# ScalarE instead of VectorE copies the next group's turned tokens into the queries' layout

## The chip, the core and the metric

The kernel runs on one core of a Trainium2 chip. The metric is the device time in microseconds (us) of one execution; the kernel before took 451.93 us in the median of three runs (451.66 to 452.38). One execution of it was also recorded by the hardware profiler, and every row below comes from that one.

## The reference, cut to what matters

Inputs are 32 images of 16 x 16 tokens with 64 channels. The layer is window attention with a local convolution, then a mixture of experts:

```
x = x + conv_attention(layernorm_over_channels(x))   # q, k, v: 1x1 convs to 8 heads of 32
    # per 8x8 window and head: dots = q k^T * scale; attn = softmax(dots); out = attn v
    # out += 3x3 conv of v (+ bias); then a 1x1 conv back to 64 channels
t = tokens of x
t = t + experts(layernorm(t))   # gate: 8 logits, top 2, softmax of the two;
                                # each expert: 64 -> 256, gelu, -> 64
```

The kernel folds the weights of q and k into one matrix per head, so that the scores of a window are tokens x (matrix x tokens). The plain tokens, turned so that channels lie on the partitions, therefore stand in for the queries.

## The kernel before, in words

The 8192 tokens are 64 tiles of 128, worked on in 16 groups of four tiles. A loop `body(g)`, written out once per engine, goes over the groups; I call one turn a pass, numbered by g, and its four quarters slots 0 to 3 (`u` in the code), one for each tile. Each engine has its own queue and works it off strictly in the written order; semaphores, waited on by count, tie the queues together. The order of the work is that of the program text. From about 310 us on a second part follows, in which the experts work on gathered rows; none of the changed lines runs there.

In pass g, tile by tile: TensorE makes the scores of tile u (L1509) and, mixed with them, the attended values of the tile of the pass before (L1512), and turns probabilities (L1551). VectorE takes the maximum of the scores (L1202), subtracts it (L1205), and for the tile before sums the exponentials (L1210) and inverts the sums (L1213). ScalarE makes the exponentials (L833) and copies turned probabilities (L821) and values (L793) out of PSUM. GpSimd normalises the probabilities (L672), normalises tokens two groups ahead (L547 to L554), does a part of the second layer norm (L576 to L599) and, from pass 8 on, sends rows to memory (L642).

For the next group (`nxt`, g + 1), pass g also prepares scores:

- slot 1: TensorE turns the tokens (L1582), ScalarE copies them out (L815), and TensorE spreads them into the PSUM bank `turn[XT]` (L1593). VectorE copies that bank into `xq`, in the layout of the queries (L1221, semaphore `bd_ready`), after its sum and its inverse of that slot.
- slot 2: TensorE makes the first two of four key products (L1432). Then it waits for `bd_ready` of the next group, because its next work, the turned result of the group two passes back (L1618, "the YT turns"), writes into the same bank as XT. Three of the nine convolution taps follow (L1527). ScalarE, after the value copy L793 and the probability copy L821, copies the key products 0 and 1 (L785, `keys_out`), then makes the exponential of that slot.
- slot 3: TensorE waits until key copy 0 has emptied the bank, makes key product 2, and so for 1 and 3.

The YT turns are there in passes 2 to 17; the copy and the wait for it in passes 2 to 14 (in passes -1, 0 and 1 there is a copy but no turn behind it). VectorE adds the residual (L1229, L1231) out of the YT bank.

Of the kernel before, what the change touches and what calls it, by code (L numbers as in the profile page):

```python
# [17 lines left out]
HEADS, DK, WSZ = 8, 32, 8  # L18
# [5 lines left out]
TG = 4  # L24
# [29 lines left out]
def at(g, per, extra):  # L54

    return g * per + extra


def sh(g, d):
    return g + d  # L60


def real(g):

    return 0 <= g < NG


def is_step(g, s):
    return g == s


def tile(g, u):

    return sh(g, u // TG), u % TG
# [6 lines left out]
def wait(eng, sem, value):  # L81

    if value > 0:
        eng.wait_ge(sem, value)
# [82 lines left out]
def program(nc, x, w_qk, w_vh, w_v, w_local, b_local, w_out, b_out, wg, bg, w1, b2, w2b1, cst, cst16, rows_hbm, out):  # L167
    ctx = ExitStack()
    with ctx:
# [3 lines left out]
        def sem(name):  # L173
            return ctx.enter_context(nc.semaphore(name))
# [101 lines left out]
        xq = bd[:, :, :, 0]  # L276
# [31 lines left out]
        wvo_ready = sem("wvo_ready")  # L308
# [22 lines left out]
        xt_done = sem("xt_done")  # L331
        xsp_ready = sem("xsp_ready")
        bd_ready = sem("bd_ready")
# [3 lines left out]
        dots_done = sem("dots_done")  # L337
# [71 lines left out]
        XSWAP, X16, XT, A0, A1, YT, A2, A3 = range(8)  # L409
        turn = [banks[5 + (k + 1) % 3] for k in range(8)]  # L410
# [18 lines left out]
        def half(bank):  # L429
            return bank[:, 0:256].bitcast(F16)  # L430
# [263 lines left out]
        def _(act):  # L694
# [55 lines left out]
            def ranks_out(b):  # L750

                n = TG * BATCH[b][1]
                wait(act, rank_done, b + 1)
                wait(act, pos_ready, b)
                wait(act, counts_ready, min(b, ASIDE))
                nc.scalar.copy(rk[:, 0:n + 1], rank_words(b).rearrange("p (t k) -> p t k", k=CLS)).then_inc(rank_ready, 1)
# [23 lines left out]
            def keys_out(nxt, pr):  # L780

                wait(act, a_done, at(nxt, PAIRS, pr + 1))
                wait(act, dots_done, at(nxt, TG, -TG))
                dst = aa[:, nxt % 2, pr, :].rearrange("p (n ty c) -> p ty n c", n=2, c=WSZ)
                nc.scalar.mul(dst, turn[a_turn[pr]][:].rearrange("p (ty n c) -> p ty n c", n=2, c=WSZ), 1.0 / WS).then_inc(a_ready, 1)  # L785
# [9 lines left out]
            def body(g):  # L795
                nxt = sh(g, 1)
                for u in range(TG):
# [10 lines left out]
                    if u == 1 and real(nxt):  # L808
# [5 lines left out]
                        src = half(turn[X16])  # L814
                        nc.scalar.copy(xsp[:, nxt % 3, :, 1:1 + HI, 2:2 + WI],  # L815
                                       src.rearrange("p (m y c) -> p m y c", m=IG, y=HI)).then_inc(xsp_ready, 1)
                    t, v = tile(g, u - 3)
# [4 lines left out]
                    if u == 1 and real(nxt):  # L822
                        for b, k in due("ranks_out", g, u):
                            ranks_out(b)
                    if u == 2 and real(nxt):
                        keys_out(nxt, 0)
                        keys_out(nxt, 1)
                    t, v = tile(g, u)
# [28 lines left out]
                    if u == 1 and real(g):  # L857
# [3 lines left out]
                        src = turn[XSWAP][:].rearrange("p (n t c) -> p t n c", n=2, t=TG)  # L861
# [11 lines left out]
                    for b, k in due("ranks_out", g, u):  # L873
                        if b > 3:
                            ranks_out(b)
            steps(body, -1, LAST)

            def rows_t(j):
# [19 lines left out]
        def _(dve):  # L898
            n = [0]
# [284 lines left out]
            def body(g):  # L1184
                nxt, prv2, nn = sh(g, 1), sh(g, -2), sh(g, 2)
# [11 lines left out]
                for u in range(TG):  # L1197
                    t, v = tile(g, u)
                    if real(t):
                        src = dots[v % 2][:].rearrange("p (h j) -> p h j", h=HEADS)  # L1200
# [6 lines left out]
                    t, v = tile(g, u - 1)  # L1207
                    if real(t):
# [2 lines left out]
                        wait(dve, sum_ready, at(t, TG, v + 1))  # L1211
                        wait(dve, pn_ready, at(t, TG, v - 1))
                        nc.vector.reciprocal(rs[:, v % 2], sm[:, v % 2]).then_inc(rs_ready, 1)  # L1213
                    if u == 1 and real(nxt):

                        b = nxt % 2
                        src = turn[XT][:].rearrange("p (t y n c) -> p t y n c", t=TG, y=WSZ, n=2)
                        dst = xq[:, b].rearrange("p (t n) (y c) -> p t y n c", n=2, y=WSZ)
                        wait(dve, xt_done, at(nxt, 1, 1))
                        wait(dve, dots_done, at(nxt, TG, -TG))  # L1220
                        nc.vector.tensor_copy(dst, src).then_inc(bd_ready, 1)  # L1221
                    if u == 2 and real(prv2):

                        src = turn[YT][:].rearrange("p (t k c) -> p t k c", t=TG, k=2)
                        b = prv2 % 2
# [88 lines left out]
                    if is_step(g, 0) and u == 0:  # L1314
                        rsqrt(2, QT // 2, QT)
            steps(body, -2, LAST)

            last_blocks()
# [46 lines left out]
        def _(pe):  # L1365
# [124 lines left out]
            def scores_and_values(g, u):  # L1490

                t, v = tile(g, u)
                tz, vz = tile(g, u - 4)
                if real(t):
                    if v == 0:
                        wait(pe, a_ready, at(t, PAIRS, PAIRS))
                        wait(pe, bd_ready, at(t, 1, 1))
                    wait(pe, sub_ready, at(t, TG, v - 1))
                if real(tz):
                    wait(pe, pt_ready, at(tz, TG, vz + 1))  # L1500
                    wait(pe, xw_ready, at(tz, 1, 1))
                    wait(pe, z_ready, at(tz, TG, vz))
                zo = zb[:].rearrange("p (a y n c) -> p a y n c", a=PAIRS, y=WSZ, n=2)
                for w in range(2):
                    j0 = (w * TG + v) * WT
                    for k in range(2):
                        same, other = slice(k * C, (k + 1) * C), slice((1 - k) * C, (2 - k) * C)
                        if real(t):
                            scored = nc.tensor.matmul(dots[v % 2][same, w * 2 * P:(w + 1) * 2 * P], xq[same, t % 2, 2 * v + w],  # L1509
                                                      aa[same, t % 2, :, j0:j0 + WT], start=True, stop=True)  # L1510
                        if real(tz):
                            valued = nc.tensor.matmul(zo[other, :, :, w, :], xw[same, tz % 2, 2 * vz + w],  # L1512
                                                      pt[same, vz % 2, 2 * w:2 * w + 2], start=True, stop=True)
                if real(t):
                    scored.then_inc(dots_done, 1)
                if real(tz):
                    valued.then_inc(z_done, 1)
# [36 lines left out]
            def body(g):  # L1554
                nxt, prv, prv2 = sh(g, 1), sh(g, -1), sh(g, -2)
                for u in range(TG):
                    if u == 3 and real(nxt):
                        wait(pe, a_ready, at(nxt, PAIRS, 1))
                        do_a(nxt, 2)
                        wait(pe, a_ready, at(nxt, PAIRS, 2))  # L1560
                        do_a(nxt, 3)
                    scores_and_values(g, u)
                    transposed(g, u)
                    nb = nxt % 2
# [183 lines left out]
```

## Time and profile before

| what | value |
|---|---|
| median of three runs | 451.93 us |
| the profiled execution | 450.36 us, of which 448.6 us from the first to the last instruction |
| mean granted TensorE clock | 0.974 of full speed |
| TensorE busy | 409.8 us, 91% |
| VectorE busy | 351.9 us, 78% |
| ScalarE busy | 334.9 us, 75% |
| GpSimd busy | 304.3 us, 68% |

In the rows below PE is TensorE, DVE VectorE, ACT ScalarE and POOL GpSimd. A row of the timeline gives the start, the duration, the engine, the line of the code, the operation, what it writes and from what, the shapes, and how many instructions are merged into it; the bracket is the idle time of the engine just before, and what ended it. ScalarE's instructions overlap by some 0.1 us: the next one starts before the last has ended. The times of matmuls are modelled at their ends, so starts are the safer numbers. A row of a group by line gives the total busy time and the mean duration in ns.

### The profile page before, as it was taken

Reading aid. Unit: us, or ns where it says so; the run is one execution under the profiler, and the core shown is the slowest. Engines: PE = TensorE matmul, PEld = TensorE weight load, DVE = VectorE, ACT = ScalarE, POOL = GpSimd, SP = SyncE. Lnnn points to the kernel's source line nnn. Section 1 sums busy time; section 2 is a strip of 40 time slices with the busy share of each in tenths; the row PEclk is TensorE's granted clock in tenths of the full one; section 3 lists DMA queues with packets and bytes.
Section 4 is the critical chain, followed back from the end, with each engine's and each line's share of the span. In section 5 each row is a group of like instructions: output and inputs, shape, how many; then the busy total and the mean of one; then the engine's idle time right before and its main releaser. Section 6 shows DMA issues by size and latency. Waiting matters only on the chain. (4 is left out here: it accounts for less than half of the span.)

```text
span 448.6 us, 12510 instructions
## 1 busy us (share of the span) xinstructions
PE 409.8 (91%) x3921; PEld 277.0 (62%) x3921; DVE 351.9 (78%) x1240; ACT 334.9 (75%) x889; POOL 304.3 (68%) x406
## 2 busy tenths in 40 slices
PE   6897989899999899899899789698999999999995
PEld 5354434445454444445445345245999999999995
DVE  4688979977888978868969989888876688778532
ACT  2466688788877787777787665444988898888884
POOL 4233434775855889888888858466777777777765
PEclk8899989999999999989999899989999999999998
DMA  9916800000000000000000000014332222222310
GB/s 221 233 48 124 183 2 2 1 1 1 2 1 2 14 20 20 21 18 14 20 21 14 24 26 32 19 49 105 99 75 76 64 58 59 62 71 73 78 45 0
DMA packets 36168, 22.42 MB, mean 50 GB/s; under 512 B 13648, under 2 KB 33855, under 8 KB 36104
## 3 DMA queue, kind: packets, MB, share of 16 engines
q1 hardware_dynamic: 30264, 14.70, 14.7%
q0 software_dynamic: 4960, 6.45, 4.4%
q10 hardware_dynamic: 880, 0.48, 0.7%
q8 instruction: 32, 0.52, 0.5%
q14 instruction: 32, 0.26, 0.2%
HBM read 13.07 MB, written 9.27 MB: 50 GB/s over the span
## 5 line engine op out<-in xcount | busy, mean ns | idle before, releaser
L672 POOL TENSOR_TENSOR pn<-pe_,rs 128x512 f32<-128x512 f32 x64 | 67.2, 1050 | 65.4 <-DVE rs L1213 61.3
L1509 PE MATMUL bank<-aa,bd 64*64 64x256 f32 x512 | 70.5, 392 | 12.2 <-ACT pt L821 8.7
L642 POOL DMA_INDIRECT rows_hbm<-rowb,posu x64 | 65.7, 1026 | 23.2 <-issue 17.2
L687 POOL DMA_INDIRECT out<-bt,zs x63 | 62.8, 996 | 21.5 <-issue 16.1
L1512 PE MATMUL bank<-pt,bt 64*64 64x256 f32 x512 | 70.5, 393 | 0.0
L1202 DVE TENSOR_REDUCE mx<-bank 128x8 f32<-128x512 f32 x64 | 43.8, 684 | 31.4 <-PE bank L1509 31.0
L833 ACT ACTIVATE pe_<-sc 128x512 f32<-128x512 f32 x64 | 40.6, 635 | 33.2 <-DVE sc L1205 23.0
L1509 PEld LDWEIGHTS bank<-aa,bd 64*64 64x64 f32 x512 | 33.5, 133 | 46.0 <-issue 35.7
L793 ACT COPY zs<-bank 128x512 f32<-128x512 f32 x64 | 37.2, 581 | 15.0 <-PE bank L1512 14.9
L1205 DVE TENSOR_TENSOR sc<-bank,mx 128x512 f32<-128x512 f32 x64 | 44.2, 691 | 2.2
L1325 DVE SCALAR_TENSOR_TENSOR bt<-bank,zs 128x64 f32<-128x64 f32 x91 | 25.4, 280 | 25.6 <-PE bank L1692 24.3
L1527 PE MATMUL bank<-xsp,cv 128*128 128x512 f16 x144 | 42.3, 402 | 2.8 <-DMA cv<-cv 2.0
L1210 DVE TENSOR_REDUCE sm<-pe_ 128x8 f32<-128x512 f32 x64 | 43.2, 675 | 0.0
L1551 PE MATMUL bank<-ident,pn 128*128 128x128 f32 x256 | 42.7, 290 | 0.0
L1551 PEld LDWEIGHTS bank<-ident,pn 128*128 128x128 f32 x256 | 27.2, 142 | 25.1 <-issue 20.4
L894 ACT ACTIVATE aa<-bank,wrec 128x128 f32<-128x128 f32 x112 | 35.6, 376 | 4.3 <-PE bank L1678 0.4
L821 ACT COPY pt<-bank 128x512 f32<-128x512 f32 x64 | 37.8, 591 | 0.9 <-PE bank L1551 0.9
L785 ACT ACTIVATE aa<-bank 128x512 f32<-128x512 f32 x64 | 35.1, 604 | 3.1 <-PE bank L1432 3.1
L687 POOL DMA_INDIRECT out<-bt,oidx x28 | 28.5, 1018 | 8.5 <-issue 4.6
L1512 PEld LDWEIGHTS bank<-pt,bt 64*64 64x64 f32 x512 | 31.8, 133 | 2.4 <-ACT pt L821 1.0
L1538 PE MATMUL bank<-zs,wvo 128*64 128x512 f32 x128 | 31.9, 621 | 0.0
L1692 PE MATMUL bank<-wrec,aa 128*128 128x64 f32 x224 | 29.6, 275 | 0.0
(298 smaller groups left out, 1042.0 us busy)
## 6 DMA issues: line engine op xcount, KB each, us to landing
zs<-rows_hbm SPq DMA_DIRECT2D x91, 66.0 KB, 2.2
wloc<-in_L_conv_w_local SPq DMA_DIRECT2D x2, 1152.0 KB, 8.8
rows_hbm<-zrow SPq DMA_DIRECT2D x1, 1914.0 KB, 13.6
x_sb<-in_x SPq DMA_DIRECT2D x3, 512.0 KB, 10.9
wloc<-in_L_ffn_W SPq DMA_DIRECT2D x2, 512.0 KB, 6.8
rows_hbm<-rowb,posu POOLq DMA_INDIRECT x64
out<-bt,zs POOLq DMA_INDIRECT x63, 2.3
wrec<-in_w2b SPq DMA_DIRECT2D x1, 520.0 KB, 4.3
```

Source lines behind the costliest of these rows:

```text
L642: nc.gpsimd.indirect_dma_start(out=rows_hbm, out_offset=bass.IndirectOffsetOnAxis(ap=posu[:, t:t + 1], axis=0), in_=rowb[:, t], in_offset= ...
L672: nc.gpsimd.tensor_tensor(pn[:, v % 2, :].rearrange("p (h j) -> p h j", h=HEADS), pe_[:, v % 2], rs[:, v % 2].unsqueeze(2).broadcast_to([P ...
L687: nc.gpsimd.indirect_dma_start(out=out, out_offset=bass.IndirectOffsetOnAxis(ap=idx_j, axis=0), in_=ob[:, j % LANES], in_offset=None, boun ...
L821: nc.scalar.copy(pt[:, v % 2], ptb[:].rearrange("p (a b) -> p a b", a=PAIRS)).then_inc(pt_ready, 1)
L833: nc.scalar.activation(pe_[:, v % 2], sc[:, v % 2], ACT.Exp, scale=SCALE / XS / XS).then_inc(exp_ready, 1)
L1202: nc.vector.tensor_reduce(mx[:, v % 2], src, axis=AX.X, op=ALU.max).then_inc(mx_ready, 1)
L1205: nc.vector.tensor_tensor(sc[:, v % 2], src, mx[:, v % 2].unsqueeze(2).broadcast_to([P, HEADS, WT]), ALU.subtract).then_inc(sub_ready, 1)
L1210: nc.vector.reduce_sum(sm[:, v % 2], pe_[:, v % 2], axis=AX.X).then_inc(sum_ready, 1)
L1509: scored = nc.tensor.matmul(dots[v % 2][same, w * 2 * P:(w + 1) * 2 * P], xq[same, t % 2, 2 * v + w], aa[same, t % 2, :, j0:j0 + WT], star ...
L1512: valued = nc.tensor.matmul(zo[other, :, :, w, :], xw[same, tz % 2, 2 * vz + w], pt[same, vz % 2, 2 * w:2 * w + 2], start=True, stop=True)
L1527: last = nc.tensor.matmul(attb[:], cv[:, k].rearrange("p a c -> p (a c)"), rhs, start=(k == 0), stop=False, skip_group_check=True)
L1551: last = nc.tensor.transpose(ptb[:, pr * P:(pr + 1) * P], pn[:, v % 2, pr * P:(pr + 1) * P], ident[:])
```

## The change

ScalarE makes the copy into `xq`, in slot 2 rather than slot 1, at the head of its copies of the key products; VectorE's copy is gone. The semaphore and its consumers stay. A wait of TensorE for `wvo_ready` is added ahead of the first scores, because the order between VectorE's copy and the write of `wvo` no longer follows from the queue.

```diff
@@ scalar, body(g), slot u == 2
                     if u == 2 and real(nxt):
+                        wait(act, xt_done, at(nxt, 1, 1))
+                        wait(act, dots_done, at(nxt, TG, -TG))
+                        nc.scalar.copy(xq[:, nxt % 2].rearrange("p (t n) (y c) -> p t y n c", n=2, y=WSZ),
+                                       turn[XT][:].rearrange("p (t y n c) -> p t y n c", t=TG, y=WSZ, n=2)).then_inc(bd_ready, 1)
                         keys_out(nxt, 0)
                         keys_out(nxt, 1)
@@ vector, body(g), slot u == 1
-                    if u == 1 and real(nxt):
-                        b = nxt % 2
-                        src = turn[XT][:].rearrange("p (t y n c) -> p t y n c", t=TG, y=WSZ, n=2)
-                        dst = xq[:, b].rearrange("p (t n) (y c) -> p t y n c", n=2, y=WSZ)
-                        wait(dve, xt_done, at(nxt, 1, 1))
-                        wait(dve, dots_done, at(nxt, TG, -TG))
-                        nc.vector.tensor_copy(dst, src).then_inc(bd_ready, 1)
@@ tensor, scores_and_values(g, u)
                         wait(pe, bd_ready, at(t, 1, 1))
+                        if is_step(t, 0):
+                            pe.wait_ge(wvo_ready, 1)
```

## Rows read from the trace of the kernel before

**Rows 1.** Busy time by stretch: passes 5 to 6, then two of passes 9 and 11.

```profile
core 0: us, PE busy (x) PEld busy (x) DVE busy (x) ACT busy (x) POOL busy (x), PEclk, DMA share, GB/s
105.60:120.10 14.50, 14.36 (x135) 7.58 (x134) 11.01 (x26) 12.08 (x24) 10.59 (x22) 1.00 0.01 2
...
156.40:164.00 7.60, 7.57 (x73) 3.97 (x73) 6.00 (x21) 6.08 (x13) 7.13 (x11) 1.00 0.07 20
188.30:197.30 9.00, 9.00 (x72) 4.60 (x73) 5.59 (x19) 6.18 (x13) 7.84 (x14) 0.81 0.06 18
```

**Rows 2.** Groups by line: ScalarE's copies out of PSUM and VectorE's copy of XT.

```profile
L785 ACT ACTIVATE aa<-bank 128x512 f32<-128x512 f32 x64 | 35.1, 604 | 3.1 <-PE bank L1432 3.1
...
L856 ACT ACTIVATE ys<-bank,ybias 128x512 f32<-128x512 f32 x16 | 10.8, 677 | 6.3 <-PE bank L1538 6.3
...
L1221 DVE COPY bd<-bank 128x512 f32<-128x512 f32 x16 | 10.6, 660 | 0.0
...
L862 ACT COPY bt<-bank 128x512 f32<-128x512 f32 x16 | 9.3, 582 | 0.0
```

**Rows 3.** Timeline of pass 9, slot 2: VectorE, TensorE, ScalarE.

```profile
165.10 0.69 DVE L1202 TENSOR_REDUCE mx<-bank 128x8 f32<-128x512 f32 x1 [0.85 <-PE bank L1509]
...
166.46 0.60 PE L1618 MATMUL bank<-ident,ys 128*128 128x128 f32 x4
...
167.40 1.10 ACT L785 ACTIVATE aa<-bank 128x512 f32<-128x512 f32 x2
...
168.06 0.39 PE L1432 MATMUL bank<-xsp,g_hi 128*128 128x512 f16 x1 [0.30 <-ACT aa L785]
```

**Rows 4.** Timeline of pass 8, slots 2 and 3: ScalarE, TensorE.

```profile
149.94 1.09 ACT L785 ACTIVATE aa<-bank 128x512 f32<-128x512 f32 x2
...
150.14 0.60 PE L1618 MATMUL bank<-ident,ys 128*128 128x128 f32 x4
...
151.29 0.38 PE L1432 MATMUL bank<-xsp,g_hi 128*128 128x512 f16 x1
...
152.37 0.63 ACT L833 ACTIVATE pe_<-sc 128x512 f32<-128x512 f32 x1 [1.33 <-issue]
```

**Rows 5.** Timeline of pass 5, slot 2: TensorE, ScalarE.

```profile
105.60 0.60 PE L1618 MATMUL bank<-ident,ys 128*128 128x128 f32 x4
...
106.07 1.10 ACT L785 ACTIVATE aa<-bank 128x512 f32<-128x512 f32 x2
```

**Rows 6.** Timeline of pass 17: YT turns that wait for ScalarE.

```profile
283.08 0.69 ACT L856 ACTIVATE ys<-bank,ybias 128x512 f32<-128x512 f32 x1 [2.09 <-PE bank L1538]
...
283.91 0.63 PE L1618 MATMUL bank<-ident,ys 128*128 128x128 f32 x4 [0.88 <-ACT ys L856]
```

**Rows 7.** Timeline of pass 1, slot 2: VectorE, ScalarE, TensorE.

```profile
43.28 0.67 DVE L1202 TENSOR_REDUCE mx<-bank 128x8 f32<-128x512 f32 x1
...
43.74 1.09 ACT L785 ACTIVATE aa<-bank 128x512 f32<-128x512 f32 x2
...
44.65 0.38 PE L1432 MATMUL bank<-xsp,g_hi 128*128 128x512 f16 x1
```

**Rows 8.** Timeline of TensorE: long waits of passes 4, 9 and 11.

```profile
87.51 0.88 PE L1527 MATMUL bank<-xsp,cv 128*128 128x512 f16 x3 [0.73 <-ACT ys L856]
...
156.38 0.40 PE L1509 MATMUL bank<-aa,bd 64*64 64x256 f32 x1 [1.75 <-ACT pt L821]
...
188.28 0.40 PE L1509 MATMUL bank<-aa,bd 64*64 64x256 f32 x1 [1.89 <-ACT pt L821]
```

**Rows 9.** Timeline: VectorE's inverse and GpSimd's normalising after slots 2 and 3.

```profile
172.28 0.20 DVE L1213 RECIPROCAL rs<-sm 128x8 f32<-128x8 f32 x1
...
173.03 1.03 POOL L672 TENSOR_TENSOR pn<-pe_,rs 128x512 f32<-128x512 f32 x1
...
205.89 1.04 POOL L672 TENSOR_TENSOR pn<-pe_,rs 128x512 f32<-128x512 f32 x1 [0.97 <-DVE rs L1213]
...
242.00 1.04 POOL L672 TENSOR_TENSOR pn<-pe_,rs 128x512 f32<-128x512 f32 x1 [1.45 <-DVE rs L1213]
```

## The prediction, made before the changed kernel ran

> **What bounds the kernel now.** I read the page's busy times first, then busy time by stretch, the waits of TensorE, and last the timeline of every pass around the copy. TensorE has the largest share, and the stretches say that this is no average over idle and full parts: from 105.60 to 120.10 us it is busy 14.36 of 14.50 us at full clock, while VectorE is busy 11.01 and ScalarE 12.08 [rows 1]. From about 88 us to 147 us (passes 4 to 7) its waits are of 0.1 to 0.3 us, so what is added to its queue there is added to the time. Earlier there are a few waits of its own, of which one matters, 0.73 us at 87.51 us [rows 8]. From pass 8 on GpSimd also sends rows, and it too becomes full: busy 7.13 of 7.60 us from 156.40 us, with gaps of 0.1 to 0.5 us that belong to its issues [rows 1]. There TensorE waits 1.75 us at 156.38 us and 1.89 us at 188.28 us for ScalarE's copy of probabilities [rows 8]; that copy was late because ScalarE had stood before its exponential until 152.37 us [rows 4], and the timeline shows GpSimd still normalising the tile two before it. Waits of this kind close passes 8, 10, 12 and 14 (1.70 us after pass 12, 3.34 after 14). So there are two regimes: TensorE bound up to pass 7, and from pass 8 GpSimd bound in the even passes and TensorE bound in the odd ones.
>
> **What is removed.** VectorE loses 16 copies of 0.66 us [rows 2], 10.6 us in all. They buy next to nothing, since the instruction behind the copy mostly waits for TensorE: in pass 9 the next maximum had stood idle for 0.85 us [rows 3], which becomes some 1.4 us. Only in passes 1, 2, 3 and 6 does the maximum follow without a wait, as at 43.28 us [rows 7]; there the next thing on TensorE's path depends on ScalarE or TensorE, not on it. I take 0; the upper bound is in the rivals.
>
> **What is added on ScalarE.** One copy of 128x512 f32 out of PSUM, with a permuted write in runs of eight. No row shows this copy on ScalarE; the nearest, the key copies L785, write in the same runs and take 0.604 us, the others 0.582 and 0.677 us [rows 2]. I take 0.60 (bounds 0.58 and 0.68). As ScalarE's instructions overlap, it moves what is behind it by 0.48 us, the step between the two copies before and after it. It never waits for XT, which ended at 163.48 us in pass 9, some 4 us before ScalarE gets there. Queued behind it are the key copies 0 and 1, the exponential, and in slot 3 the key copies 2 and 3.
>
> **The wait that gets late.** TensorE's YT turns wait for this copy. Before, VectorE's copy had been done for 2 us when TensorE came. Now the copy starts where key copy 0 starts today and ends 0.60 us later; TensorE then needs to react. After a key copy it took 0.05 us, but the YT turns that waited for ScalarE in pass 17 started 0.14 us after its end (283.08 + 0.69 to 283.91) [rows 6]; being the same instruction, I take 0.15. So the turns start 0.75 us after today's start of key copy 0. Behind them in the queue are three taps and key product 2, which starts 1.15 us after the turns when nothing holds it (150.14 to 151.29) [rows 4].
>
> - Short case: pass 8. 149.94 + 0.75 = 150.69 against 150.14, late by 0.55 [rows 4]. Eight passes are like it, 2, 3, 4, 6, 8, 10, 12, 14, with 0.55 to 0.58.
> - Long case, where ScalarE comes with a backlog of token halves: pass 9. 167.40 + 0.75 = 168.15 against 166.46, late by 1.69; key product 2 at 168.15 + 1.15 = 169.30 against 168.06, where it waited 0.30 today: late by 1.24 [rows 3]. Passes 7, 11 and 13 show the same to 0.01. In pass 5, 106.07 + 0.75 - 105.60 = 1.22 [rows 5].
> - Pass 1 has no YT turns; key product 2 waits for key copy 0: 43.74 + 0.48 + 0.60 + 0.05 = 44.87 against 44.65 [rows 7], 0.25 with the next product. Passes -1 and 0: ScalarE stands idle for more than the copy before key copy 0, 0.
>
> The wait for `wvo_ready` has been over for some 5 us when the first scores start: 0.
>
> **What of it reaches the end.** Passes 1 and 2: 0.25 + 0.58. Pass 3: TensorE's 0.55 falls into the 0.73 us at 87.51 [rows 8], which ends with a chain over VectorE that the change does not lengthen: 0. Passes 4 and 6: 0.55 each. Passes 5 and 7: 1.22 + 1.24. Together 4.39 us. Passes 8, 10, 12 and 14: the wait for GpSimd that closes them, 1.70 us and more, takes up the 0.55: 0. Pass 9: VectorE's inverse, 172.28 + 0.20, moves by 1.24 to 173.72; GpSimd normalised that tile from 173.03 [rows 9], so it starts late by 0.74, and by the next tile, where it had 0.43 us to spare, by 0.8. Pass 11: here GpSimd already waited 0.97 us for VectorE [rows 9], so 1.24 would count in full. But TensorE had come late into that pass: after the wait at 188.28 its clock fell, 0.81 as a mean over 9.00 us, where the same work took 7.60 us at full clock [rows 1]; 1.40 us. The delays before it shrink that wait to 1.89 - 1.24 - 0.55 + 0.8 = 0.9 us, and waits of 1.75 and 1.70 us did not lower the clock, so I let the fall go: 1.24 - 1.40 = -0.2. Pass 13: GpSimd waited 1.45 us at 242.00 [rows 9], so all of it, 1.24, goes into the chain that the page shows as the last. Sum: 4.39 + 0.8 - 0.2 + 1.24 = 6.2 us. After 255 us there is no copy left, and everything is moved as a whole.
>
> On the profiled execution, 450.36 us, that is 456.6. Its median sister runs took 451.93, 1.57 more; the step is the same on either, so I predict 451.93 + 6.2 = 458.1 us, 1.4% slower. About 0.2% (0.9 us) is what a measurement of this kernel can tell from no change.
>
> **Rivals.**
>
> 1. *GpSimd takes up everything from pass 8 on.* It is full over whole passes, and if it starts each tile later than I read, the 1.24 of passes 9 and 13 are hidden too. For: rows 1, and the slack of 0.55 us at 173.03. Against: the two waits for VectorE of 0.97 and 1.45 us [rows 9]. Only 4.4 stays: 456.3 us.
> 2. *The new stalls lower TensorE's clock.* Five long cases leave TensorE idle for about 1.5 us. For: after the wait of 1.89 us the clock was 0.81 of full as a mean over 9 us, which is between the two levels, 1.2 and 2.4 GHz. Against: after 1.75 us it stayed at 1.00 [rows 1, 8]. Price 1.40 us a time: two of them 460.9, all five 465.1 us. [...]
> 3. *Faster: VectorE is what counts.* If ScalarE had the copy done before TensorE reaches the YT turns, no stall would come, and VectorE's relief would be left: in passes 1, 2, 3 and 6 the maximum could start 0.57 + 0.56 + 0.09 + 0.29 = 1.5 us earlier in all (against the end of the scores it waits for), and without the clock's fall at 188.28 another 1.4 us: 449.0 us. The point that decides: ScalarE must come to the copy 0.55 us earlier than today in the short and 1.69 us earlier in the long cases. Against: its backlog there is its own work, without an idle gap in pass 9 from 164.3 us on, and no VectorE result that it waits for is moved up.
> 4. *No change.* The stalls come, but go into waits that exist anyway, as in pass 8. Against: passes 4 to 7 have none to take them. 451.9 us.
>
> **How the numbers follow.** Forecast 0.57; rival 1: 0.18; rival 2: 0.13; rival 3: 0.06; rival 4: 0.06. Hence faster 0.06, same 0.06, slower 0.88. The forecast's own range, with the copy at 0.58 to 0.68, the reaction at 0.05 to 0.15 (0.1 on each of some ten places) and the fall of the clock kept or not, is 456.5 to 460. For 8 in 10 I reach down past rival 1, to 454.6, and up to two falls of the clock, 461.0.
>
> **What would show it.** In the changed profile the YT turns of every pass from 2 to 14 should name ScalarE's new copy as what ended their wait, some 0.5 us in the even passes and 1.5 to 1.7 in the odd ones from 5; key product 2 should wait for key copy 0 no more. VectorE's idle time before the maximum should rise by about the 10 us that it loses in work. GpSimd's waits for the inverse should grow in passes 9, 11 and 13, and the waits that close the even passes should shrink. Busy TensorE time should stay as it is. It would be wrong if the stalls are there and the span is not 4 us longer, or if the stretch from 88 to 147 us, which has nothing to hide them, is not some 3.5 us longer.

## The result, and the profile after

The changed kernel took 458.64 us in the median of four runs (455.11 to 460.2), against 452.15 us of the kernel before beside it: a ratio of 1.015, 95% interval 1.0109 to 1.0191, so 1.5% slower. On another chip it was 458.41 against 449.39 us, 1.0183 (1.0136 to 1.0229). The forecast was 458.1 us.

The profiled execution took 460.2 us, 458.4 us of span, at a mean granted clock of 0.960. TensorE is busy 416.8 us, VectorE 343.6, ScalarE 344.0, GpSimd 303.9: VectorE lost 8 us, ScalarE gained 9, and the span grew by 9.8. In the changed code the lines are L829 (the copy on ScalarE), L785 (key copies), L838 (exponential), L1207 (maximum), L1218 (inverse), L1226 (residual), L1429 (key products), L1508 (scores), L1617 (YT turns).

The groups by line, after; the columns are those of [rows 2].

```profile
L1207 DVE TENSOR_REDUCE mx<-bank 128x8 f32<-128x512 f32 x64 | 43.8, 685 | 38.4 <-PE bank L1508 38.3
...
L1617 PE MATMUL bank<-ident,ys 128*128 128x128 f32 x64 | 10.4, 285 | 10.0 <-ACT bd L829 9.1 <-ACT ys L861 0.9
...
L829 ACT COPY bd<-bank 128x512 f32<-128x512 f32 x16 | 9.6, 598 | 0.7 <-PE bank L1592 0.7
...
L1226 DVE TENSOR_TENSOR tmp<-bank,x_sb 128x256 f32<-128x256 f32 x16 | 6.7, 418 | 9.4 <-PE bank L1617 9.2
```

The second row is the change in one line: TensorE stood idle for 9.1 us before the YT turns, and ScalarE's copy ended that. It was 13 waits, and the matmuls of no other line waited for the copy, as the list of who waited for L829 shows:

```profile
  PE bank L1617: 9.1, 13
```

The copy takes 0.598 us, a tenth less than on VectorE [rows 2]. VectorE put its free time into waiting. Before, the rows of the maximum and of the residual were

```profile
L1202 DVE TENSOR_REDUCE mx<-bank 128x8 f32<-128x512 f32 x64 | 43.8, 684 | 31.4 <-PE bank L1509 31.0
...
L1229 DVE TENSOR_TENSOR tmp<-bank,x_sb 128x256 f32<-128x256 f32 x16 | 6.1, 382 | 1.4 <-PE bank L1618 1.4
```

so the idle time rose by 7.0 us before the maximum (the forecast was about 10) and by 8.0 us before the residual. The work that was taken from VectorE had stood in front of waits.

Pass 9, slots 2 and 3, the stretch of [rows 3], in the timeline after:

```profile
171.41 0.69 DVE L1207 TENSOR_REDUCE mx<-bank 128x8 f32<-128x512 f32 x1 [1.42 <-PE bank L1508]
...
173.71 0.60 ACT L829 COPY bd<-bank 128x512 f32<-128x512 f32 x1
...
174.36 0.66 PE L1617 MATMUL bank<-ident,ys 128*128 128x128 f32 x4 [1.43 <-ACT bd L829]
...
175.56 0.38 PE L1429 MATMUL bank<-xsp,g_hi 128*128 128x512 f16 x1
```

The copy ends at 173.71 + 0.60 = 174.31 and the turns start 0.05 us later. Key product 2 no longer waits for key copy 0, as it did in [rows 3]; it now comes 1.20 us behind the turns. VectorE's idle time before the maximum went from 0.85 to 1.42 us.

Pass 8, the short case of [rows 4], and pass 5, that of [rows 5], after:

```profile
156.22 0.59 ACT L829 COPY bd<-bank 128x512 f32<-128x512 f32 x1
...
156.87 0.66 PE L1617 MATMUL bank<-ident,ys 128*128 128x128 f32 x4 [0.29 <-ACT bd L829]
...
158.07 0.38 PE L1429 MATMUL bank<-xsp,g_hi 128*128 128x512 f16 x1
...
158.66 0.63 ACT L838 ACTIVATE pe_<-sc 128x512 f32<-128x512 f32 x1 [0.85 <-issue]
```

```profile
109.41 0.60 ACT L829 COPY bd<-bank 128x512 f32<-128x512 f32 x1
...
110.06 0.66 PE L1617 MATMUL bank<-ident,ys 128*128 128x128 f32 x4 [0.96 <-ACT bd L829]
```

The bracket shows 0.29 us in the short case although the turns are late by some 0.45 us (without the wait they would follow the last key product, started at 156.20, by 0.22): the end of a matmul is modelled past the moment at which the next can start. Lateness is read from starts.

TensorE's waits at the heads of passes 13 and 15 before, which [rows 8] does not show:

```profile
221.00 0.40 PE L1509 MATMUL bank<-aa,bd 64*64 64x256 f32 x1 [1.70 <-ACT pt L821]
...
254.35 0.61 PE L1509 MATMUL bank<-aa,bd 64*64 64x256 f32 x1 [3.34 <-ACT pt L821]
```

TensorE's long waits after, which answer to these and to [rows 8]; 227.64 and 261.69 us are the heads of passes 13 and 15:

```profile
90.30 0.88 PE L1526 MATMUL bank<-xsp,cv 128*128 128x512 f16 x3 [0.32 <-ACT ys L861]
...
162.68 0.40 PE L1508 MATMUL bank<-aa,bd 64*64 64x256 f32 x1 [1.26 <-ACT pt L821]
...
195.16 0.40 PE L1508 MATMUL bank<-aa,bd 64*64 64x256 f32 x1 [1.18 <-ACT pt L821]
...
227.64 0.40 PE L1508 MATMUL bank<-aa,bd 64*64 64x256 f32 x1 [1.22 <-ACT pt L821]
...
261.69 0.65 PE L1508 MATMUL bank<-aa,bd 64*64 64x256 f32 x1 [2.83 <-ACT pt L821]
```

Every one is shorter than before: 0.73 became 0.32, 1.75 became 1.26, 1.89 became 1.18, 1.70 became 1.22, 3.34 became 2.83. These waits have swallowed the short stalls of passes 3, 8, 10, 12 and 14. Since the same instruction stands in both traces, its two starts give the delay up to there, and the steps between them the prediction's terms:

| up to the head of | before | after | delay | step | predicted step |
|---|---|---|---|---|---|
| taps in pass 4 | 87.51 | 90.30 | 2.79 | 2.79 | 0.83 |
| pass 9 | 156.38 | 162.68 | 6.30 | 3.51 | 3.56 |
| pass 11 | 188.28 | 195.16 | 6.88 | 0.58 | 0.80 |
| pass 13 | 221.00 | 227.64 | 6.64 | -0.24 | -0.20 |
| pass 15 | 254.35 | 261.69 | 7.34 | 0.70 | 1.24 |
| end of the span | 448.6 | 458.4 | 9.8 | 2.46 | 0 |

The middle rows are the change, 4.55 us together. They hold one thing that is not: in the trace of before the clock fell at 188.28 us [rows 1], and the step of -0.24 is what is left after those 1.40 us. The first and the last row are mostly TensorE's clock, as the rows by stretch after show:

```profile
core 0: us, PE busy (x) PEld busy (x) DVE busy (x) ACT busy (x) POOL busy (x), PEclk, DMA share, GB/s
16.00:20.00 4.00, 3.51 (x14) 1.33 (x14) 0.44 (x2) 2.58 (x4) 0.00 (x0) 0.50 1.35 218
...
88.40:154.00 65.60, 60.75 (x541) 31.09 (x534) 49.74 (x132) 54.84 (x112) 40.28 (x70) 1.00 0.01 1
154.00:261.50 107.50, 95.19 (x841) 49.12 (x841) 84.27 (x282) 86.27 (x178) 91.03 (x145) 1.00 0.06 18
...
261.70:271.80 10.10, 9.88 (x64) 4.74 (x64) 8.09 (x24) 5.81 (x14) 6.99 (x8) 0.69 0.10 34
```

From 88.40 to 261.50 us, with all stalls in it, the granted clock is 1.00, the level of 2.4 GHz. It is low at the start (1.00 in the same stretch of before) and after the wait of 2.83 us (0.82 from 254.40 to 264.00 us before).

### The profile page after: what moved, and what is told of

The parts are those of the page before. It is cut to its first block and busy times, and to the rows that moved or that the text cites. A ratio compares the mean times of both kernels' runs of the same rounds, so it can differ in the third digit from the quotient of the medians.

```text
span 458.4 us, 12510 instructions
## 1 busy us (share of the span) xinstructions
PE 416.8 (91%) x3921; PEld 278.5 (61%) x3921; DVE 343.6 (75%) x1224; ACT 344.0 (75%) x905; POOL 303.9 (66%) x406
## 5 line engine op out<-in xcount | busy, mean ns | idle before, releaser
L1508 PE MATMUL bank<-aa,bd 64*64 64x256 f32 x512 | 71.5, 396 | 10.1 <-ACT pt L821 6.5
L1207 DVE TENSOR_REDUCE mx<-bank 128x8 f32<-128x512 f32 x64 | 43.8, 685 | 38.4 <-PE bank L1508 38.3
L838 ACT ACTIVATE pe_<-sc 128x512 f32<-128x512 f32 x64 | 40.7, 637 | 31.9 <-DVE sc L1210 23.9
L1508 PEld LDWEIGHTS bank<-aa,bd 64*64 64x64 f32 x512 | 34.0, 135 | 44.4 <-issue 34.2
L785 ACT ACTIVATE aa<-bank 128x512 f32<-128x512 f32 x64 | 35.4, 609 | 3.2 <-PE bank L1429 3.2
```

Of the source, the lines that this page charges most:

```text
L838: nc.scalar.activation(pe_[:, v % 2], sc[:, v % 2], ACT.Exp, scale=SCALE / XS / XS).then_inc(exp_ready, 1)
L1207: nc.vector.tensor_reduce(mx[:, v % 2], src, axis=AX.X, op=ALU.max).then_inc(mx_ready, 1)
```

## The experiments

Theory A is the prediction's: TensorE's YT turns wait for a copy that now stands behind ScalarE's backlog, and each pass pays what is left of that stall after the waits that are there anyway. Theory B: the price is ScalarE's added load, some 0.5 us a pass, wherever it stands. Theory C: the clock and the start-up. The kernel before took 450.97 us in the median beside the first four, 450.85 beside the next four, 449.39 beside the last two.

**The copy behind the key copies.**

```diff
-                        <the copy into xq>
                         keys_out(nxt, 0)
                         keys_out(nxt, 1)
+                        <the copy into xq>
```

> The copy stands behind key copies 0 and 1 instead of ahead of them. Theory A (TensorE's YT turns wait for the copy at its place in ScalarE's queue): the turns wait 0.96 us more than in the changed kernel, about 1.5 us in the short and 2.6 us in the long passes; summed over passes 2 to 7, 9, 11 and 13 as in the prediction, some 14 us over the kernel before, about 466 us. Theory B (ScalarE's added load of some 0.5 us a pass, wherever it stands, is the price): as the changed kernel, about 458.5 us. Theory C (the loss is a lower TensorE clock and start-up, not the order): 456 to 460 us.

471.56 us, 1.0476 (1.0439 to 1.0512). The YT turns of passes 8 and 9, and the spread of the tokens in pass 9:

```profile
162.66 0.44 PE L1617 MATMUL bank<-ident,ys 128*128 128x128 f32 x2 [1.27 <-ACT bd L831]
...
175.37 0.39 PE L1592 MATMUL bank<-xsp,both 128*128 128x512 f16 x1 [0.74 <-ACT xsp L815]
...
181.31 0.55 PE L1617 MATMUL bank<-ident,ys 128*128 128x128 f32 x3 [2.41 <-ACT bd L831]
```

Both stalls grew by just 0.98 us, 0.29 to 1.27 and 1.43 to 2.41, the two places that the copy was moved back. The load is the same, so theory B is out as the main cause. The total went past theory A too, by 6 us: the short stalls of passes 8 to 12 filled the closing waits and did not vanish in them, and TensorE met new waits for ScalarE, 0.74 us at L1592 above. I had added up the stalls against today's slack alone. Part of the new waits begins on VectorE: in passes 9, 11 and 13 one small instruction of it, of 0.16 to 0.23 us in the changed kernel's trace, took 1.5 us; in pass 9 it ended at 171.05, 0.04 us behind GpSimd's normalising (169.97 + 1.04 = 171.01):

```profile
169.54 1.51 DVE L1006 TENSOR_TENSOR gs<-topi 128x8 f32<-128x8 uint32 x1
```

How much of the 6 us that is was not measured.

**ScalarE's load alone.**

```diff
+                        wait(act, bd_ready, at(nxt, 1, 1))
+                        wait(act, dots_done, at(nxt, TG, -TG))
+                        nc.scalar.copy(xq[:, nxt % 2], xq[:, nxt % 2])
                         keys_out(nxt, 0)
```

> VectorE makes the copy as in the kernel before and signals it; ScalarE copies the finished tile onto itself at the place where the changed kernel copies it, so that it has the load and nobody's bank waits for it. Theory A: only the key copies come 0.48 us later, which counts where key product 2 waits for them, passes 1, 5, 7 and 13: about 1.7 us, 453.8 us. Theory B: the whole loss, about 458.5 us.

453.68 us, 1.0072 (1.0039 to 1.0104). Pass 9, YT turns and key product 2:

```profile
170.55 0.60 PE L1621 MATMUL bank<-ident,ys 128*128 128x128 f32 x4
...
172.68 0.39 PE L1435 MATMUL bank<-xsp,g_hi 128*128 128x512 f16 x1 [0.82 <-ACT aa L785]
```

The turns do not wait; key product 2 waits 0.82 instead of 0.30 us, 0.52 us more. That is the load: the copy of the tile onto itself starts 0.52 us ahead of key copy 0 (171.49 and 172.01 us). Less than half of the loss is there without the late signal.

**An early copy on ScalarE.**

```diff
@@ scalar, slot 1, behind the copy into xw; the one in slot 2 is gone
+                    if u == 1 and real(nxt):
+                        <the copy into xq>
```

> ScalarE makes the copy, but at the end of slot 1, behind the copy of the window's tokens (bt) and ahead of the token halves. Theory A: the copy ends before TensorE reaches the YT turns in every pass, no stall is left there, and only the later key copies cost as in the load alone: about 454 us. Theory B: about 458.5 us.

451.36 us, 1.0032 (0.9993 to 1.0072): not to be told from the kernel before. Pass 9:

```profile
165.68 0.60 ACT L867 COPY bd<-bank 128x512 f32<-128x512 f32 x1
...
166.81 0.60 PE L1618 MATMUL bank<-ident,ys 128*128 128x128 f32 x4
...
168.91 0.39 PE L1430 MATMUL bank<-xsp,g_hi 128*128 128x512 f16 x1 [0.79 <-ACT aa L785]
```

The same copy on the same engine, done 0.53 us before the turns start, costs nothing at them. This is the plainest showing of theory A: it is the place in the queue.

The forecast here was 454 us, 2.6 us more than came. The traces show why the medians of this kernel and of the load alone say little about each other: from the taps in pass 4 to the head of pass 9 both lose the same, 1.13 us here (86.77 to 156.77 us) and 1.16 us with the load alone (90.44 to 160.47), against 87.51 to 156.38 before. What else separates these two traces lies ahead of pass 4. Over the same stretch the changed kernel lost 3.51 us, so about a third of its loss there is load and the rest the late signal.

**Taps ahead of the YT turns**, in the changed kernel.

```diff
@@ tensor, slot 2
                             do_a(nxt, 1)
+                        if real(prv):
+                            taps(prv, 3, 6)
                         if real(prv2):
                             <wait for bd_ready, YT turns>
-                    if u in (2, 3) and real(prv):
+                    if u == 3 and real(prv):
                         taps(prv, 3 * u - 3, 3 * u)
```

> The changed kernel, but TensorE makes the three taps of slot 2 ahead of the YT turns instead of behind them, 0.7 us of work that needs no ScalarE. Theory A: the short stalls of 0.3 to 0.5 us vanish, the long ones of 1.5 us shrink to some 0.5 us at key product 2: about 454 us. Theory B: TensorE's order is all one, 458.5 us.

454.41 us, 1.0118 (1.0073 to 1.0163). The turns of pass 8 and of pass 9:

```profile
154.42 0.60 PE L1619 MATMUL bank<-ident,ys 128*128 128x128 f32 x4
...
171.63 0.66 PE L1619 MATMUL bank<-ident,ys 128*128 128x128 f32 x4 [0.72 <-ACT bd L829]
```

The short stall is gone, the long one is 1.43 - 0.72 = 0.71 us shorter: the taps cover their own length, by a change on TensorE alone. In the trace the delay grows by 0.21 us from the taps in pass 4 (89.95 us) to the head of pass 15 (257.00 us), where the changed kernel's grew by 4.55. The times show less: 1.0118 here and 1.015 or 1.0183 for the changed kernel, with intervals that overlap.

**The change in some passes only.** In four kernels ScalarE copies in the passes named and VectorE in the others (TensorE's wait for `wvo_ready` is in them too):

```diff
@@ scalar, slot 2
+                        if g in (5, 7, 9, 11, 13):      # or (8, 10, 12, 14), (4, 5, 6, 7), (-1, 0, 1, 2, 3)
+                            <the copy into xq>
@@ vector, slot 1
-                    if u == 1 and real(nxt):
+                    if u == 1 and real(nxt) and g not in (5, 7, 9, 11, 13):
```

> The change in passes 5, 7, 9, 11 and 13 alone; VectorE copies in the others. Theory A (each pass pays what TensorE's stall at the YT turns leaves after the waits that are there anyway): the sum of the long terms, 1.22 + 1.24 + 0.8 + 0.4 + 1.24, some 4.9 us over the kernel before, about 456 us, with stalls of 1 to 1.5 us in these passes and none elsewhere. Theory B (a price per copy on ScalarE, 5 of 16): some 2 us, 453 us.

454.37 us, 1.0079 (1.0049 to 1.011), 3.6 us by the ratio; 4.9 were expected. Five stalls, 0.96 and four times 1.43 us, none elsewhere. The sizes of passes 9 and 13 were too large, as in the table above.

> The change in passes 8, 10, 12 and 14 alone. Theory A: the stalls of 0.3 us are there, and the waits of 1.7 us and more that close these passes become shorter by as much; 0 us (-0.5 to 0.3), about 451 us. Theory B, 4 of 16 copies: 1.7 us, 452.7 us.

450.55 us, 1.0008 (0.9973 to 1.0043). The turns of pass 8 and the head of pass 9:

```profile
149.81 0.44 PE L1626 MATMUL bank<-ident,ys 128*128 128x128 f32 x2 [0.29 <-ACT bd L830]
...
155.62 0.40 PE L1517 MATMUL bank<-aa,bd 64*64 64x256 f32 x1 [1.26 <-ACT pt L821]
```

The stall is there, the wait of 1.75 us is 1.26, and nothing is lost that can be told: four of the copies are free.

> The change in passes 4 to 7 alone, where nothing but TensorE bounds. Theory A: 0.3 to 0.55 in the two short and 1.0 to 1.24 us in the two long ones, 3.0 to 3.6 us, about 454.3 us; the stretch from the YT turns of pass 4 to those of pass 8 grows by that, nothing after it. Theory B, 4 of 16 copies: 1.7 us, 452.7 us, as the late even passes.

455.35 us, 1.0073 (1.0032 to 1.0114), 3.3 us by the ratio, the same number of copies as the last. From pass 3 to pass 8 the turns are delayed by 3.34 us (75.65 against 76.01, 153.12 against 150.14 us in the trace of before), as forecast.

> The change in passes -1 to 3 alone, the part that the other selections left out. Theory A: 0.25 in pass 1, 0.3 to 0.6 in pass 2, nothing left of pass 3 behind the wait of TensorE in pass 4; 0.5 to 0.9 us over the kernel before. In the trace the YT turns of passes 4 to 15 stand by a constant amount from those before. Theory B, 5 of 16 copies: 2 us. Theory C (the copy on ScalarE in the first passes slows the start-up, where the changed kernel's profile lost 2.8 us up to pass 2): 2 to 3 us, in place before pass 2.

452.73 us, 1.0052 (1.0017 to 1.0087), 2.3 us by the ratio. Expected by A were 0.5 to 0.9. The trace does not show where more would come from: the YT turns stand 0.38 us ahead of those of before in pass 4 and 0.36 us ahead in pass 8. The clock falls in pass 9 (0.81 over 9 us), where nothing was changed, but the kernel before has such a fall in pass 11, and at the head of pass 15 this trace is still 0.52 us ahead (253.83 against 254.35 us). Its 1.8 us of longer span come behind that. Nor can a trace resolve 0.5 us here: two kernels that leave passes -1 to 3 as before have the turns of pass 4 at 90.60 (late even passes) and 92.00 us (odd passes), before at 91.40. So the term stays open, 0.8 to 3.9 us by the interval.

**The changed kernel again**, for theory C.

> The changed kernel once more, to set its time and its start-up beside that of the others on one chip. Theory A: 5.5 to 7 us over the kernel before; the start-up up to pass 2 differs from run to run without the change, so this profile may lose anything from 0.5 to 3 us there. Theory C: again some 2.8 us up to pass 2.

458.41 us, 1.0183, so 8.2 us more (6.1 to 10.3) where 5.5 to 7 were expected. Its profiled execution had a lower clock in the expert part (0.94 from 310 to 460 us) and was longer (463.85 us), so it is read only up to there:

```profile
88.34 0.63 PE L1526 MATMUL bank<-xsp,cv 128*128 128x512 f16 x2 [0.36 <-ACT ys L861]
...
160.67 0.40 PE L1508 MATMUL bank<-aa,bd 64*64 64x256 f32 x1 [1.24 <-ACT pt L821]
...
193.12 0.40 PE L1508 MATMUL bank<-aa,bd 64*64 64x256 f32 x1 [1.15 <-ACT pt L821]
...
226.69 0.40 PE L1508 MATMUL bank<-aa,bd 64*64 64x256 f32 x1 [1.19 <-ACT pt L821]
```

Against 87.51 and 156.38 us [rows 8] that is 0.83 and 4.29, the predicted 0.83 and a step of 3.46. So theory C's 2 us of start-up are not the change's: this trace of the same code has the full clock there. The kernel with the load alone, in which VectorE copies, has the low one. The two rows, in this order:

```profile
16.00:20.00 4.00, 3.46 (x24) 1.65 (x25) 1.42 (x3) 2.58 (x4) 0.00 (x0) 1.00 1.35 218
...
16.00:20.00 4.00, 3.51 (x15) 1.32 (x14) 0.51 (x2) 2.57 (x4) 0.00 (x0) 0.50 1.35 218
```

Further on, the steps of passes 9 and 13 come again, 0.55 and 0.69 us (the head of pass 15 is at 260.73 us), but that of pass 11 is 0.85 instead of -0.24, with the clock at 1.00. In that pass the small VectorE instruction of the first experiment took 2.36 us and ended 0.03 us after GpSimd's normalising, and TensorE behind it waited 0.40 and 0.74 us for ScalarE:

```profile
194.30 2.36 DVE L1006 TENSOR_TENSOR gs<-topi 128x8 f32<-128x8 uint32 x1
...
195.59 1.04 POOL L672 TENSOR_TENSOR pn<-pe_,rs 128x512 f32<-128x512 f32 x1
```

So the step of one pass can differ by 1.1 us between two executions of the same code.

**A mixture.** The early copy on ScalarE, but VectorE's in passes 5, 7, 9, 11 and 13, where ScalarE has its backlog, was the one version that might beat both.

> ScalarE makes the copy early, at the end of slot 1, in all passes but 5, 7, 9, 11 and 13, where VectorE makes it as before. Theory A: no stall at the YT turns, no key product that waits longer in the odd passes, and VectorE's relief of up to 1 us in passes 1 to 4 as the early copy alone showed it; 0.5 to 1 us faster than the kernel before, about 450.2 us, which 5 rounds can hardly tell from it. Theory B, 11 of 16 copies: some 455 us.

451.54 us, 1.0004 (0.9975 to 1.0034): no faster than the kernel before. Whether VectorE's relief is worth anything stays below what can be told; the 1 us that the early copy's trace gained up to the turns of pass 3 (75.28 against 76.01 us, after 60.06 against 59.82 in pass 2) is also in the kernel with the late even passes alone (75.21, after 59.98), in which those passes are as before.

## Why the prediction was right

- *The mechanism.* All thirteen YT turns from pass 2 to 14 wait for ScalarE's copy, and only they: shown by the rows after, by the dose (two instructions further back in the queue, 0.98 us more stall), and by the early copy, which takes the stall away and leaves the load.
- *Where it counts.* Two regimes: passes 4 to 7 pay in full (3.51 predicted as 3.56, and 3.3 us when changed alone), the late even passes nothing that can be told (1.0008), because a wait closes them anyway and shrinks by as much. That GpSimd holds this wait is argued from the times, not tested: ScalarE's exponential at 152.37 us before [rows 4] and 158.66 us after starts 0.09 and 0.08 us behind the end of GpSimd's normalising (151.23 + 1.05 and 157.52 + 1.06).
- *The number* is in part luck. The steps from pass 4 to the head of pass 15 add up to 4.55 us where 5.4 were forecast, and the four runs gave 6.8 us by the ratio (4.9 to 8.6), the other chip 8.2 (6.1 to 10.3). The term of -0.2 for pass 11 credits the change with a fall of the clock that is in the one profiled execution of before; so the measured -0.24, taken against the same trace, confirms little. Seven experiments have a wait of 1.71 to 1.88 us at the same place and no fall behind it. If most runs of the kernel before have none there, pass 11 costs 1.16 and the steps add up to 6.8 with the 0.83 of the first passes; the record does not show whether they do. Nor could 0.9 us be told from no change, as the prediction had it: the intervals here are of 1.3 to 2.1 us to either side.
- *The reaction of TensorE* was taken as 0.15 us and is 0.05 us; the key product behind the turns comes after 1.20 instead of 1.15 us. The two nearly cancel, 1.19 for 1.24 in the long case.
- *Pass 13, and in part pass 9, were mis-sized*: the terms "1.24" and "0.8" are 0.70 and 0.58 with the passes behind them. The prediction let VectorE's chain move by the full stall. But the addition of the positions on VectorE, behind the inverse, ends with GpSimd's normalising. Before, and then after, in passes 9 and 13:

```profile
172.61 1.73 DVE L1039 TENSOR_TENSOR pr_<-rk,cnt 128x224 f32<-128x224 f32 x1
...
237.23 1.70 DVE L1039 TENSOR_TENSOR pr_<-rk,cnt 128x224 f32<-128x224 f32 x1
```

```profile
180.06 1.24 DVE L1044 TENSOR_TENSOR pr_<-rk,cnt 128x224 f32<-128x224 f32 x1
...
245.00 1.24 DVE L1044 TENSOR_TENSOR pr_<-rk,cnt 128x224 f32<-128x224 f32 x1
```

```profile
180.00 1.04 POOL L672 TENSOR_TENSOR pn<-pe_,rs 128x512 f32<-128x512 f32 x1 [0.64 <-DVE rs L1218]
...
244.95 1.05 POOL L672 TENSOR_TENSOR pn<-pe_,rs 128x512 f32<-128x512 f32 x1 [0.64 <-DVE rs L1218]
```

  In pass 9 GpSimd's instruction ended at 173.03 + 1.03 = 174.06 [rows 9] and VectorE's at 174.34, 0.28 later; after, at 181.04 and 181.30, 0.26 later. VectorE started 0.5 us closer to that end and was as soon done, so about 0.5 us of the stall was regained; in pass 13 the two starts are 7.77 and the two ends 7.31 us apart. GpSimd's waits for the inverse therefore did not all grow, as forecast: 0 became 0.64 us in pass 9, but 0.97 became 0.65 in pass 11, and the 1.45 of pass 13 [rows 9] stayed. The Trainium skill, "SBUF — State Buffer", "SBUF: two separate sides", says that a VectorE instruction with two operands in SBUF and a GpSimd instruction that reads there lock each other out of the ports they share for the whole instruction; the four ends here agree, and so does L1006 above, 0.16 us in a gap between GpSimd's instructions (196.30 us in the first trace) and 1.5 or 2.36 us beside them.
- *Rival 1*, GpSimd takes up everything from pass 8 on, is true in part: of the stall of 1.2 us in passes 9 and 13, 0.58 and 0.70 us count and the rest is hidden.
- *Rival 2*, the clock, did not happen: 1.00 through all stalls from pass 4 on in both traces, five of them of 0.96 to 1.47 us. The Trainium skill, "TensorE: Matmul & The Clock Gate", section "HAM oscillation — how this bites in real kernels", describes a loop in which the engine waits longer for data in every turn than it computes, and starts each turn at half clock. The passes here are not of that kind, 1.47 us of stall in 15 us and more, and no such loop showed. The fall after 188.28 us is absent after the change.
- *What was missed in the profile*: busy TensorE time was to stay and rose by 7.0 us. Of that, 2.7 us lie in the first 112 matmuls (18.42 to 21.08 us) and 3.7 us behind the head of pass 15, both at the lower clock. The second trace has 1.00 at the start and over 10 us behind the head of pass 15, so that part of the 9.8 us is not the change.

## What to carry to other kernels

When work moves between engines, ask first where it lands in the new queue and who waits for it there: the same 0.6 us copy cost nothing that the times can tell at the end of slot 1, 7 to 8 us in slot 2 ahead of the key copies, and 20 us behind two of them. Read the delay of a wait from the starts of the same instruction in both traces, stretch by stretch: a stall counts in full where the waiting engine has no waits of its own and not at all where it does. A less busy engine gives no time back if the instruction behind the removed one was waiting already.

## What the runs showed of the hardware

TensorE's granted clock fell to 0.81 over 9 us after some waits of 1.7 to 1.9 us and not after others (1.75 us: no fall before, one in the kernel with passes 4 to 7 and, after 1.76 us, in that with the first passes); after all of 1.15 to 1.47 us in the changed kernel, in both its traces, it stayed at 1.00. And of the stalls of 2.41 to 2.45 us of the copy behind the key copies, those of passes 7, 9 and 11 did not lower it, while that of pass 13 was followed by 0.81 over 9 us:

```profile
145.00:180.00 35.00, 29.39 (x261) 1.00 0.03 11
180.00:215.00 35.00, 29.36 (x261) 1.00 0.05 17
...
250.40:259.40 9.00, 8.94 (x68) 0.81 0.02 8
```

So the length of a wait alone does not tell whether the clock falls. At the start, the clock was 0.50 or 1.00 in the same stretch of the same code, which is worth some 2 us from one execution to the next (the YT turns of pass 2 at 62.60 and 60.63 us in the two traces of the changed kernel).
